# An edge network on one core: 4 KB pieces for the hidden layer's moves, 64 pieces for the table's clears

### Which function is being tuned?

```
# round 1
agg = segment_sum(edge_weight[:, None] * x[src], dst)
x   = layernorm(x + relu((x + agg) @ W1 + b1) @ W2 + b2)
# round 2
h1  = x @ lin1_w.T
a   = softplus(edge_attr @ nn_w1.T + nn_b1) - log 2          # "hidden", one row of 128 per edge
W   = (softplus(a @ nn_w2.T + nn_b2) - log 2) * c[:, None]   # c: a cosine of edge_weight
h2  = h1 + segment_sum(W * h1[dst], src)
out = layernorm(x + h2 @ lin2_w.T + lin2_b)
```

### Which lines change?

The tensor `hidden` in memory is laid out so that both halves of a partition lie side by side, and its store and its load name 128 runs of 4,096 bytes in place of 256 runs of 2,048 bytes. The clear of a block of 512 table rows is written from 64 partitions with 4,224 bytes each in place of 128 partitions with 2,112 bytes each; for that, the tile of zeros has twice the columns. Four clears of two blocks at the end of the stage take 128 runs of 4,224 bytes. The bytes moved, the number of DMA instructions and their waits stay as they were.

```diff
-        hid_d = nc.dram_tensor("hidden", [T + 1, 2, P, HE], f32, kind="Internal").ap()
+        hid_d = nc.dram_tensor("hidden", [T + 1, P, 2, HE], f32, kind="Internal").ap()
...
-        zero = sb("zero", [P, 4 * RW], f32)
+        zero = sb("zero", [P, 8 * RW], f32)
...
-                            sp.dma_start(hid_d[ds(t, 1), :, :, :].rearrange("o h p e -> p (o h) e"), hid[:, :, :]).then_inc(hid_st, 16)
+                            sp.dma_start(hid_d[ds(t, 1), :, :, :].rearrange("o p h e -> p (o h e)"), hid[:, :, :].rearrange("p h e -> p (h e)")).then_inc(hid_st, 16)
...
-                                sp.dma_start(sorted_d[k][ds(row, BLOCK), :].rearrange("(p g) d -> p (g d)", p=P), zero[:, :]).then_inc(blocks_cleared, 16)
+                                sp.dma_start(sorted_d[k][ds(row, BLOCK), :].rearrange("(p g) d -> p (g d)", p=P // 2), zero[0:P // 2, :]).then_inc(blocks_cleared, 16)
...
-                            sp.dma_start(sorted_d[q // TABLE_PARTS][ds(row, 2 * BLOCK), :].rearrange("(k p g) d -> p k (g d)", k=2, p=P),
-                                         zero[:, :].rearrange("p (o e) -> p o e", o=1).broadcast_to([P, 2, 4 * RW])).then_inc(blocks_cleared, 16)
+                            sp.dma_start(sorted_d[q // TABLE_PARTS][ds(row, 2 * BLOCK), :].rearrange("(p g) d -> p (g d)", p=P),
+                                         zero[:, :]).then_inc(blocks_cleared, 16)
...
-                sp.dma_start(hid[:, :, :], hid_d[ds(t + 1, 1), :, :, :].rearrange("o h p e -> p (o h) e")).then_inc(hid_in, 16)
+                sp.dma_start(hid[:, :, :].rearrange("p h e -> p (h e)"), hid_d[ds(t + 1, 1), :, :, :].rearrange("o p h e -> p (o h e)")).then_inc(hid_in, 16)
```

### What did one profiled run look like?

How to read it: one execution, slowest core, us unless ns; L and a number is a source line. 1 busy time by engine, 2 the same in 40 slices (tenths; PEclk the granted TensorE clock), 3 DMA queues, 4 the chain that set the end, 5 groups by cost and what they waited for, 6 DMA issues and landing times. The chain is left out here.

```text
span 9317.4 us, 208987 instructions
## 1 busy us (share of the span) xinstructions
PE 5990.9 (64%) x34918; PEld 4825.9 (52%) x35190; DVE 6507.7 (70%) x20428; ACT 3475.4 (37%) x6781; POOL 6326.0 (68%) x6541
## 2 busy tenths in 40 slices
PE   2666666666666666666655556666666666666676
PEld 1444444444444444444444446666666666666665
DVE  7777777777777766666655557777777777777655
ACT  2333333333333333334544443333333333333202
POOL 2777777777777777775377777777777777777400
PEclk8776667666777666767755558888888888888787
DMA  3444444444444444444444446666666666666554
GB/s 104 147 149 146 149 144 146 148 146 144 146 149 149 147 145 145 149 147 144 144 134 134 134 135 203 205 205 205 205 206 205 206 206 208 204 206 208 171 167 147
DMA packets 803242, 1533.31 MB, mean 165 GB/s; under 512 B 193070, under 2 KB 206820, under 8 KB 802707
## 3 DMA queue, kind: packets, MB, share of 16 engines
q1 hardware_dynamic: 593415, 1093.58, 35.9%
q0 software_dynamic: 209456, 436.16, 15.5%
q10 hardware_dynamic: 348, 3.33, 0.1%
HBM read 967.92 MB, written 564.58 MB: 164 GB/s over the span
## 5 line engine op out<-in xcount | busy, mean ns | idle before, releaser
L1221 POOL DMA_INDIRECT sorted_messages<-rows,sidx x3224 | 3232.5, 1003 | 1154.3 <-issue 943.1
L432 POOL DMA_INDIRECT xg<-x_rows,gidx x3224 | 3051.6, 947 | 1283.2 <-issue 1038.7
L475 PE MATMUL bank<-onehot,xg 128*128 128x42 f32 x6448 | 1125.9, 327 | 1367.8 <-DMA xg<-x_rows,gidx 1354.3
L475 PEld LDWEIGHTS bank<-onehot,xg 128*128 128x128 f32 x6448 | 1009.1, 233 | 1444.9 <-DMA xg<-x_rows,gidx 1429.2
L1149 PE MATMUL bank<-hot,block_rows 128*128 128x128 f32 x9312 | 1583.7, 348 | 144.1 <-DVE hot L1303 143.9
L1149 PEld LDWEIGHTS bank<-hot,block_rows 128*128 128x128 f32 x9312 | 1539.2, 262 | 165.5 <-issue 151.8
L481 PE MATMUL bank<-attr,nn 128*128 128x512 f32 x1612 | 1464.2, 1063 | 3.1 <-DVE hid L506 2.4
L1119 PE MATMUL bank<-w_nn2T,e_hid 128*128 128x128 f32 x6448 | 1039.3, 314 | 287.2 <-DMA e_hid<-hidden 279.4
L1119 PEld LDWEIGHTS bank<-w_nn2T,e_hid 128*128 128x128 f32 x6448 | 1008.7, 226 | 241.9 <-DMA e_hid<-hidden 208.8
L1130 PE MATMUL bank<-h1w,ohT 128*128 128x128 bf16 x3224 | 354.6, 278 | 1082.8 <-DVE ohT L1250 1082.8
L1274 DVE SCALAR_TENSOR_TENSOR rows<-filt,meta,bank 128x128 f32<-128x128 f32 x3224 | 905.1, 343 | 93.8 <-DVE filt L1265 52.3
(11 more groups left out here) (180 smaller groups left out, 7315.3 us busy)
## 6 DMA issues: line engine op xcount, KB each, us to landing
block_rows<-sorted_messages SPq DMA_DIRECT2D x389, 792.0 KB
hidden<-hid SPq DMA_DIRECT2D x404, 512.0 KB
e_hid<-hidden SPq DMA_DIRECT2D x403, 512.0 KB
sorted_messages<-zero SPq DMA_DIRECT2D x403, 264.0 KB
dstb<-dst SPq DMA_DIRECT2D x403, 256.0 KB
attr<-attr_cols SPq DMA_DIRECT2D x403, 204.0 KB
xg<-x_rows,gidx POOLq DMA_INDIRECT x3224, 4.7
sorted_messages<-rows,sidx POOLq DMA_INDIRECT x3224
```

The lines of the kernel that those rows point to most:

```text
L432: pool.indirect_dma_start(xg[s][:, :], None, x_rows, bass.IndirectOffsetOnAxis(ap=gidx[s // HALF][:, s % HALF:s % HALF + 1], axis=0),).the ...
L475: nc.tensor.matmul(bank[0][:, 0:WIN], xg[s][:, :], onehot[:, s, :], start=(s == 0), stop=(s == SUB - 1)).then_inc(summed, 1)
L1221: pool.indirect_dma_start(table, bass.IndirectOffsetOnAxis(ap=sidx[b][h][:, s:s + 1], axis=0), rows[b][h][:, s, :], None).then_inc(landed[ ...
```

### What were the times without the change?

| what | us |
|---|---|
| time, median of 3 | 9307.67 (9307.09 to 9311.61) |
| the profiled execution: its own time | 9319.01 |
| the profiled execution: its span | 9317.4 |
| VectorE busy | 6507.7 |
| GpSimd busy | 6326.0 |
| TensorE matmul busy | 5990.9 |
| ScalarE busy | 3475.4 |

### What did the forecast say?

The prediction took GpSimd to set the pace in both edge stages. Of about 170 us of first-stage waits, 25 to 80 would come back, counted as 35, and nothing from the second stage's load: 9275 us, range 9170 to 9365.

### Did it help?

New time over old: 1.0026, so close to no change.

| what | before | after |
|---|---|---|
| time, median of 20 executions, us | 9305.85 (9286.29 to 9316.78) | 9330.87 (9319.23 to 9340.57) |
| ratio, 95% interval | 1 | 1.0026 (1.0019 to 1.0033) |
| the profiled execution: its own time / its span | 9319.01 / 9317.4 | 9326.12 / 9324.5 |

The kernel became slower by 25 us, 0.26%. The two profiled executions are only 7 us apart: that of before took longer than any of the 20 timed ones (9319.01 against at most 9316.78), that of after less than the median. So the pair of traces shows what the transfers do, but it cannot place the 25 us. The gathers of the first edge stage ran from 156.8 to 4,352.7 us before (not to 4,200) and from 155.9 to 4,348.8 us after: the stage is 3 us shorter in this pair, and the 7 us lie behind it.

The account below looks back on a forecast made before the run.

Parts of the forecast that it names:

- The fewer packets: First edge stage: 192 packets per tile leave the queue sharing the engines with the gathers, 0.25 to 0.6 us less per engine.
- The rival of the prediction: First stage: gathers behind pieces twice as long land 0.15 us later, about 9350 us; chance of slower by over 0.2% 0.22.
- What bounds the first stage: GpSimd issues eight gathers per tile, about 10.0 us without waits; 0.4 us above that, about 170 us, waits on landings.
- The size of a packet's fixed time: From second-stage packets of 82 ns for 1.5 KB: half or less, 20 to 50 ns, is independent of size.
- That clears in fewer pieces are less work: First stage: the clear's share of the 192 packets removed per tile, 64, counts toward 0.25 to 0.6 us less per engine.
- That gathers land sooner and give back 35 us: First stage: gathers land 0.1 to 0.2 us sooner on average, returning 25 to 80 of 170 us, counted as 35.
- The second stage gives nothing: Second edge stage: scatters fill the time at 10.5 us per tile; the load of `e_hid` is off that path.

### Why was the prediction wrong?

Forecast was 9275 us, faster with a chance of 0.48; measured 9330.87, slower by 0.26%, inside the stated range and on the other side. Two steps failed. The fewer packets were to leave the engines 0.25 to 0.6 us less work per tile; the store left them 0.04 us less each and the clears 0.44 us more. And the doubling of the tile of zeros was put at nothing, without a reason, though it carries the loss.

**The main cause was not in the prediction at all, nor in its rival.** The line that doubles the tile of zeros moves every later tile of on-chip memory by 2,112 bytes. So the first stage's tiles for the edge attributes (attr), for the softplus (the two soft tiles) and for the stored hidden layer (hid) leave multiples of 512 bytes for places 64 bytes past one. With the wider tile alone, and every transfer as before, the kernel took 1.0033 of the time before (1.0020 to 1.0046). An unused 64-byte tile in the kernel before, with nothing else changed, cost 0.35% (1.0023 to 1.0047). The whole change with an unused tile of 448 bytes, which restores the places within 512 bytes (called the padded change from here), had 0.9991 (0.9982 to 1.0000). The two add up to the result: 0.35% of 9306 is 33 us lost, 0.09% is 8 us gained, 25 us together, and 25.0 were measured. That the sum is so exact is luck: the intervals are 11 and 8 us wide to each side, and the two kernels ran on another chip than the change. The rival of the prediction, gathers held up behind pieces twice as long, was not it: the padded change has all the long pieces and was not slower.

**What bounds the first stage: right; how much of it is waiting: too little.** The prediction held that GpSimd issues eight gathers per tile in 10.0 us, and that the 0.4 us above it are waits in a loop through the landing of gathers, 170 us in all. By its own rows the waits are 68.9 and 47.9 us in 192 tiles, 0.61 us per tile, and over the whole stage they were 144.1 and 100.4 us. The place of the tiles shows in this loop: with the 64-byte tile the gathers took the same 944 ns each, TensorE waited 1434 us for them to land, against 1404 us for the padded change, and the stage was 18 us longer. Another 12 us of the 31 between the two traces lie behind the first stage and are not explained. In the traces before and after the change itself the first stage did not get longer (4,196 and 4,193 us); they are only 7 us apart and can't settle where the 25 us went.

**The size of a packet's fixed time: wrong, the first step of the sum that failed.** From a mean of 82 ns for 1.5 KB the prediction estimated that half or less, 20 to 50 ns (the half is 41), is independent of a packet's size. That mean mixes sizes and waits: in the same 600 us, 256-byte packets took 18 ns and 2,048-byte ones 84 at the median, but 110 on average. Of the medians at 256, 2,048 and 4,096 bytes (18, 84 and 159 ns) each pair leaves about 9 ns fixed. The store's 4 KB went from 171 to 166 ns, which is 0.04 us less per tile and engine.

**That clears in fewer pieces are less work: wrong in sign.** Taken from partitions 0 to 63 they took 285 ns for 4,224 bytes against 173 for two of 2,112, 0.44 us more per tile and engine, and raised the share of the 16 engines' time that SyncE's queue takes from 26.1 to 30.0%. Taken from every second partition of 128 they took 165 ns. Yet this cost little: the padded change, slow clears included, had a ratio of 0.9991.

**That gathers land sooner and give back 35 us: not borne out.** The median to landing did fall from 4.7 to 4.1 us in the traces before and after, more than forecast. But GpSimd's own waits in the loop fell only from 244.5 to 241.0 us over the stage, and TensorE's total wait for `xg` rose from 1354.3 to 1374.6 us. The median over all gathers says little about the ones that end the loop's wait. With hidden's layout alone the kernel took 0.9988 of the time before (0.9978 to 0.9998), 11 us in place of 35.

**The second stage gives nothing: not put to the test.** The load of `hidden` in half as many pieces did not get quicker. From 4,700 to 5,300 us its packets, with those of `dstb`, the edges' destinations, took 2491 us before and 2483 after. From 6,500 to 8,000 us 1132 scatters were issued in place of 1140.

**Open.** Moving attr, the two soft tiles and hid (and the small tiles behind them) cost 0.30%; hid alone 0.04% (interval to 0.13%), the gathers' tiles 0.08% (to 0.17%). Attr is the likely carrier, not a shown one. Which multiple (128, 256 or 512 bytes) matters was not tried. The gathers' tiles already stood 128 bytes past a multiple of 256 in the kernel before, so moving them tests a rule of 128 bytes and no other. How the place of attr delays the gathers is not visible in its own packets (210.7 ns moved, 209.6 and 210.5 in place).

### What carries over to other kernels?

When a change resizes an on-chip tile, look at where the tiles behind it start, before and after; a pad that keeps them in place is part of the change, and a pad alone is the cheapest control experiment. Run that control before believing an explanation that fits: here slow packets, a larger queue share and the longer time of the kernel with the clears alone all agreed, and were not the main cause. Fixed cost per packet is to be read from packets of one size against another, not from a queue's mean.

### What did the runs show of the hardware?

- Sixty-four pieces of 4,224 bytes read from partitions 0 to 63 took 241 to 285 ns each on average; read from partitions 0, 2, ... 126 they took 164.7 ns.
- Moving a few tiles by 64 bytes changed the time of a 9.3 ms kernel by 0.3% (1.0030 and 1.0035). Part of it, 18 of 31 us in one pair of traces, lay in a stage that waits for other transfers' landings.
- A 2,048-byte store packet from a source 64 bytes past a multiple of 512 took 88.8 ns on average against 86.5, with the same median of 84; this alone cost nothing that could be measured (1.0004).
- Doubling pieces from 2,048 to 4,096 bytes saved about 3% of the queue's time for a store (171 to 166 ns for 4 KB) and nothing for the load of the same tensor (2491 and 2483 us in 600 us, with another load's packets in both).
